# Attention with layer norm on eight cores: q's first chunk by halves of the tokens, and other dummies among the first products

**Profiler page.** One profiled execution on the slowest core, in us unless ns is written; L12 is line 12 of the kernel. 1 busy time (PEld: TensorE's weight loads), 2 busy tenths in 40 slices (PEclk: granted clock), 3 DMA queues, 4 the chain that ended last, 5 costly groups with the idle time before them and its releaser, 6 DMA issues.

```text
span 114.9 us, 3402 instructions; the slowest of 8 cores (113.5 to 114.9 us)
## 1 busy us (share of the span) xinstructions
PE 107.4 (93%) x1454; PEld 86.5 (75%) x1454; DVE 78.6 (68%) x113; ACT 65.5 (57%) x107; POOL 50.0 (44%) x59
## 2 busy tenths in 40 slices
PE   7689999999999999999999999999999999899930
PEld 5445888888887888888888788878888887678920
DVE  0175338098939999997836988998997853505471
ACT  4141625369450075259880079936699559984961
POOL 1000000000000775779999699358987730061430
PEclk9999999999999999999999999999999999999996
DMA  2699899981000079898320022300026112442225
GB/s 88 177 234 249 294 305 261 362 251 70 0 6 0 6 86 66 126 371 300 86 69 6 0 56 68 72 0 6 6 69 181 27 27 70 110 173 91 91 91 183
DMA packets 9183, 13.60 MB, mean 118 GB/s; under 512 B 1360, under 2 KB 3920, under 8 KB 9168
## 3 DMA queue, kind: packets, MB, share of 16 engines
q1 hardware_dynamic: 8736, 12.99, 41.9%
q10 hardware_dynamic: 432, 0.39, 1.0%
HBM read 9.18 MB, written 2.10 MB: 98 GB/s over the span
## 4 chain that ended last, share of the span: by engine, by line
PE 84%; DMA 6%; SPq 5%; DVE 1%; issue 1%; ACT 1%; ACTq 0%
PE ps_r L798 14%; PE ps_r L799 13%; PE ps_r L800 13%; PE ps_r L914 6%; PE ps_r L918 6%; PE ps_r L915 6%; PE ps_s L878 5%; SPq L271 4%; DMA x_raw<-in_xT 4%; PE ps_r L897 4%; PE ps_r L813 3%; PE ps_r L818 3%; PE ps_r L823 3%; PE ps_s L813 3%; PE ps_s L818 2%; PE ps_s L823 2%
## 5 line engine op out<-in xcount | busy, mean ns | idle before, releaser
L342 POOL TENSOR_TENSOR x_raw<-x_raw,row_max 128x1024 f32<-128x1024 f32 x8 | 15.6, 1960 | 38.1 <-DVE row_max L639 38.1
L464 ACT COPY w_stage<-w_stage 32x512 f32<-32x512 f32 x32 | 19.7, 616 | 3.2 <-PE ps_r L897 2.3
L349 POOL TENSOR_TENSOR x_raw<-x_raw,row_inv 128x1024 f32<-128x1024 f32 x8 | 15.6, 1947 | 5.3 <-DVE row_inv L645 5.3
L914 PE MATMUL ps_r<-wo_hi,oT_hi 128*128 128x512 f32 (+1 forms) x36 | 13.2, 373 | 0.0
L454 ACT ACTIVATE x_raw<-x_raw 128x1024 f32<-128x1024 f32 x8 | 8.5, 1062 | 8.1 <-POOL x_raw L342 8.0
L915 PE MATMUL ps_r<-wo_lo,oT_hi 128*128 128x512 f32 (+1 forms) x36 | 12.9, 367 | 0.0
L798 PE MATMUL ps_r<-wv_hi,x_hi 128*128 128x512 f32 x32 | 12.9, 404 | 0.0
L799 PE MATMUL ps_r<-wv_lo,x_hi 128*128 128x512 f32 x32 | 12.5, 390 | 0.0
L800 PE MATMUL ps_r<-wv_hi,x_lo 128*128 128x512 f32 x32 | 12.5, 389 | 0.0
L633 DVE TENSOR_TENSOR x_raw<-ps_s,no_edge 128x1024 f32<-128x1024 f32 x8 | 9.5, 1204 | 3.3 <-PE ps_s L878 3.3
L655 DVE STREAM_TRANSPOSE w_stage<-x_raw 128x1024 f32<-128x1024 f32 x8 | 9.8, 1219 | 2.3 <-POOL x_raw L349 2.3
(11 more groups left out here) (84 smaller groups left out, 232.8 us busy)
## 6 DMA issues: line engine op xcount, KB each, us to landing
resid<-in_x SPq DMA_DIRECT2D x4, 512.0 KB, 12.0
w_stage<-w_stage SPq DMA_DIRECT2D x32, 64.0 KB, 2.0
x_raw<-in_xT SPq DMA_DIRECT2D x7, 256.0 KB, 8.2
out<-resid SPq DMA_DIRECT2D x7, 256.0 KB, 2.2
w_stage<-in_Wk SPq DMA_DIRECT2D x4, 256.0 KB, 8.1
w_stage<-in_Wv SPq DMA_DIRECT2D x4, 256.0 KB, 7.7
x_raw<-in_Wo SPq DMA_DIRECT2D x4, 256.0 KB, 5.5
w_stage<-in_Wq SPq DMA_DIRECT2D x3, 256.0 KB, 8.5
```

What stands on the lines that cost most here:

```text
L342: nc.gpsimd.tensor_tensor(scores[p % SB], scores[p % SB], row_max[:, p % SB, :].unsqueeze(2).to_broadcast([P, HEADS, NODES]), ALU.subtract ...
L349: nc.gpsimd.tensor_tensor(scores[p % SB], scores[p % SB], row_inv[:, p % SB, :].unsqueeze(2).to_broadcast([P, HEADS, NODES]), ALU.mult).th ...
L464: nc.scalar.copy(probsT[p % 2][quadrant(b, h), h], blocksT[p % 2][quadrant(b, h), h]).then_inc(diag_copied, 1)
L914: nc.tensor.matmul(bank, hi[:, c], w_hi["o"][:, c, cols], start=c == 0, stop=False)
```

**Timings so far.**

- time, median of 3 runs: 117.05 us (116.85 to 117.38)
- profiled execution: own time, span of the slowest core: 116.69 us, 114.9 us
- span of the eight cores: 113.5 to 114.9 us
- busy share of the span: TensorE, its weight loads: 93%, 75%
- VectorE, ScalarE, GpSimd: 68%, 57%, 44%
- chain that ended last: TensorE, DMA, queue of SyncE: 84%, 6%, 5%
- TensorE busy, 35 to 65 us and 65 to 95 us: 30.00 of 30.00 us, twice
- TensorE busy, 95 to 108 us: 12.47 of 13.00 us

**Computes.**

```python
q, k, v = heads(x @ Wq + bq), heads(x @ Wk + bk), heads(x @ Wv + bv)   # x: (128, 64, 512), 16 heads of 32
scores = jnp.einsum('bhqd,bhkd->bhqk', q, k) / sqrt(32)
scores = jnp.where(adj[:, None] == 0, -jnp.inf, scores)
out = jnp.einsum('bhqk,bhkd->bhqd', softmax(scores), v)
return layernorm(x + out @ Wo + bo)                                     # float32
```

**Patch.** q's first chunk gets a function of its own, `first_q_chunk`: for each half of the tokens (256) and each half of Wq's columns it makes the products of the high parts and then those with x's low part, eight products of 256 columns for each half of the tokens; the four products with Wq's low part stay at 512 columns. VectorE makes the matching pieces in `first_pieces`: a half of Wq's high part, then the low part of x for one half of the tokens, twice, then Wq's low part. There is no dummy among q's products; in k's first chunk one of 104 columns stands behind the first and one behind the second group. `x_lo_ready` counts one more from then on. Besides, the order of jobs on the queue of SyncE, on GpSimd, ScalarE and VectorE is changed in many places, for the whole kernel; the jobs are the same.

```diff
@@ -34,7 +34,7 @@
     LAST = PAIRS - 1
     WARM_UP = 14
     WARM_UP_COLS = 104
-    RAMP_COLS = 160
+    RAMP_COLS = 96
     HALF = D // 2
 
     x_v = x.rearrange("b n d -> (b n) d")
@@ -190,6 +190,10 @@
 
             return g * CH + c + HG
 
+        def x_lo_count(g, c):
+
+            return g * CH + c + HG
+
         def tokens(p):
             return slice(p % GP * P, (p % GP + 1) * P)
 
@@ -321,8 +325,8 @@
             transpose_across(2)
             transpose_across(3)
             transpose_across(4)
+            transpose_across(5)
             store(0)
-            transpose_across(5)
             transpose_across(6)
             transpose_across(7)
             store(1)
@@ -382,35 +386,35 @@
             shift(1)
             divide(0)
             divide(1)
+            add_output_bias(0)
+            add_output_bias(1)
             shift(2)
-            add_output_bias(0)
             shift(3)
-            add_output_bias(1)
+            divide(2)
+            divide(3)
+            shift(4)
             add_output_bias(2)
...
@@ -506,45 +510,45 @@
             split_hi_first_chunk()
             weight_hi("k", 0)
             split_hi(0, 1)
+            weight_hi("k", 1)
             split_hi(0, 2)
-            weight_hi("k", 1)
+            split_hi(0, 3)
             weight_hi("k", 2)
-            split_hi(0, 3)
+            weight_hi("k", 3)
             split_hi(1, 0)
             split_hi(1, 1)
             split_hi(1, 2)
             weight_hi("v", 0)
-            weight_hi("v", 1)
+            q_to_sbuf(0)
             split_hi(1, 3)
-            weight_hi("k", 3)
-            q_to_sbuf(0)
...
@@ -595,6 +599,17 @@
                 nc.vector.tensor_tensor(x_lo[:, g, c, :], x_raw[:, g, c, :], x_hi[:, g, c, :].bitcast(F32),
                                         ALU.subtract).then_inc(x_lo_ready, 1)
 
+            def first_pieces():
+
+                for i, cols in enumerate(in_parts("q", 0)):
+                    ts = slice(i * HOST_GN, (i + 1) * HOST_GN)
+                    dve.wait_ge(w_part_in("q", 0, i), 16)
+                    nc.vector.tensor_copy(w_hi["q"][:, 0, cols], staged["q"][:, 0, cols]).then_inc(w_hi_ready["q"], 1)
+                    dve.wait_ge(x_hi_ready, i + 1)
+                    nc.vector.tensor_tensor(x_lo[:, 0, 0, ts], x_raw[:, 0, 0, ts], x_hi[:, 0, 0, ts].bitcast(F32),
+                                            ALU.subtract).then_inc(x_lo_ready, 1)
+                weight_lo("q", 0)
+
             def mark_missing_edges():
                 dve.wait_ge(adj_in, 16)
                 nc.vector.tensor_scalar(no_edge[:], adj_sb, 0, NEG, ALU.is_equal,
@@ -695,87 +710,85 @@
                 nc.vector.tensor_scalar(resid[:, LAST, cols], resid[:, LAST, cols], mean_var[:, 0:1],
                                         rstd[:, LAST:], ALU.subtract, ALU.mult).then_inc(last_normed, 1)
 
-            weight_hi("q", 0)
-            weight_lo("q", 0)
-            split_lo(0, 0)
+            first_pieces()
             weight_lo("k", 0)
             split_lo(0, 1)
             weight_hi("q", 1)
+            weight_lo("k", 1)
+            weight_hi("q", 2)
             weight_lo("q", 1)
-            weight_hi("q", 2)
-            weight_lo("k", 1)
             weight_hi("q", 3)
             weight_lo("q", 2)
+            split_lo(0, 2)
             weight_lo("k", 2)
-            split_lo(0, 2)
             split_lo(0, 3)
+            split_lo(1, 0)
+            split_lo(1, 1)
             weight_lo("q", 3)
-            weight_lo("v", 0)
+            split_lo(1, 2)
+            weight_lo("k", 3)
             transpose_biases()
             mark_missing_edges()
-            split_lo(1, 0)
-            split_lo(1, 1)
-            weight_lo("k", 3)
-            split_lo(1, 2)
-            weight_lo("v", 1)
             split_lo(1, 3)
             first_k_to_sbuf(0)
...
@@ -799,21 +812,40 @@
                 nc.tensor.matmul(dst, l_hi, r_lo, start=False, stop=False)
                 return nc.tensor.matmul(dst, l_lo, r_hi, start=False, stop=c == CH - 1)
 
+            def first_q_chunk():
+
+                for g in range(HG):
+                    ts = slice(g * HOST_GN, (g + 1) * HOST_GN)
+                    for part, cols in enumerate(in_parts("q", 0)):
+                        ms = range(cols.start // P, cols.stop // P)
+                        pe.wait_ge(x_hi_ready, g + 1)
+                        pe.wait_ge(w_hi_ready["q"], part + 1)
+                        for m in ms:
+                            nc.tensor.matmul(ps_r[:, m, ts], w_hi["q"][:, 0, m * P:(m + 1) * P], x_hi[:, 0, 0, ts],
+                                             start=g == 0, stop=False)
+                        pe.wait_ge(x_lo_ready, g + 1)
+                        for m in ms:
+                            nc.tensor.matmul(ps_r[:, m, ts], w_hi["q"][:, 0, m * P:(m + 1) * P], x_lo[:, 0, 0, ts],
+                                             start=False, stop=False)
+                pe.wait_ge(w_lo_ready["q"], 1)
+                for m in range(CH):
+                    nc.tensor.matmul(ps_r[:, m, :], w_lo["q"][:, 0, m * P:(m + 1) * P], x_hi[:, 0, 0, :],
+                                     start=False, stop=False)
+
             def project_first(n, ps, c):
 
                 def breathe():
-                    if (n, c) == ("q", 0):
-                        nc.tensor.matmul(ps_s[:1, CH - 1, :RAMP_COLS], nc.const_aps.tensor(0.0, [P, 1]),
-                                         nc.const_aps.tensor(0.0, [P, RAMP_COLS]), start=True, stop=True)
-
-                parts = len(in_parts(n, c))
+                    if c == 0:
+                        nc.tensor.matmul(ps_r[:1, 0, :WARM_UP_COLS], nc.const_aps.tensor(0.0, [P, 1]),
+                                         nc.const_aps.tensor(0.0, [P, WARM_UP_COLS]), start=False, stop=False)
+
                 pe.wait_ge(x_hi_ready, x_hi_count(0, c))
+                pe.wait_ge(w_hi_ready[n], hi_count(n, c))
                 for m in range(CH):
-                    pe.wait_ge(w_hi_ready[n], hi_count(n, c) - parts + 1 + m * parts // CH)
                     nc.tensor.matmul(ps[:, m, :], w_hi[n][:, c, m * P:(m + 1) * P], x_hi[:, 0, c, :],
                                      start=c == 0, stop=False)
                 breathe()
-                pe.wait_ge(x_lo_ready, c + 1)
+                pe.wait_ge(x_lo_ready, x_lo_count(0, c))
                 for m in range(CH):
                     nc.tensor.matmul(ps[:, m, :], w_hi[n][:, c, m * P:(m + 1) * P], x_lo[:, 0, c, :],
                                      start=False, stop=False)
@@ -822,12 +854,11 @@
                 for m in range(CH):
                     nc.tensor.matmul(ps[:, m, :], w_lo[n][:, c, m * P:(m + 1) * P], x_hi[:, 0, c, :],
                                      start=False, stop=False)
-                breathe()
 
             def finish_first(n, ps, done):
 
                 c = CH - 1
-                pe.wait_ge(x_lo_ready, CH)
+                pe.wait_ge(x_lo_ready, x_lo_count(0, CH - 1))
                 pe.wait_ge(w_lo_ready[n], CH)
                 for m in range(CH):
                     cols = slice(m * P, (m + 1) * P)
@@ -921,7 +952,9 @@
             for _ in range(WARM_UP):
                 nc.tensor.matmul(ps_r[:1, 0, :WARM_UP_COLS], nc.const_aps.tensor(0.0, [P, 1]),
                                  nc.const_aps.tensor(0.0, [P, WARM_UP_COLS]), start=True, stop=True)
-            for c in range(CH - 1):
+            first_q_chunk()
+            project_first("k", ps_s, 0)
+            for c in range(1, CH - 1):
                 project_first("q", ps_r, c)
                 project_first("k", ps_s, c)
             finish_first("q", ps_r, q_done)
```

More of the change, by code:

```diff
@@ L302, in _ @@
                 load_weight("v", Wv, c)
-            sp.wait_ge(x_lo_ready, CH)
+            sp.wait_ge(x_lo_ready, x_lo_count(0, CH - 1))
             for c in range(CH):
@@ L384, in _ @@
             divide(1)
+            add_output_bias(0)
+            add_output_bias(1)
             shift(2)
-            add_output_bias(0)
             shift(3)
-            add_output_bias(1)
+            divide(2)
+            divide(3)
+            shift(4)
             add_output_bias(2)
-            divide(2)
             add_output_bias(3)
+            shift(5)
             add_output_bias(4)
             add_output_bias(5)
[L394 to L398, removed]
+            negate_mean(0)
             divide(4)
-            negate_mean(0)
-            negate_mean(1)
             inverse_deviation(0)
@@ L405, in _ @@
             shift(7)
+            negate_mean(1)
             divide(6)
             negate_mean(2)
+            negate_mean(3)
+            divide(7)
             inverse_deviation(1)
-            divide(7)
             inverse_deviation(2)
-            negate_mean(3)
+            inverse_deviation(3)
             negate_mean(4)
-            inverse_deviation(3)
+            add_output_bias(6)
+            add_output_bias(7)
```

(72 more changed lines are left out.)

**Effect.** Slower: a run takes 10.1% more time than it did.

The kernel after takes 129.12 us (median of 6 runs, 128.99 to 129.26), the kernel before beside it 117.19 us (116.85 to 117.87): a ratio of 1.101, 95% interval 1.097 to 1.105. It is 10% slower. In every one of its runs two to six of the eight cores had a lower TensorE clock than the others, not always the same ones; since all runs show it, it is the subject here and no disturbance that could be left out.

The account below looks back on a forecast made before the run. TensorE was taken to set the time, busy without a break from 10 to 95 us. Dummies removed 1.08, dummies added -0.57, earlier start 0.56, half widths -0.3 gave 0.8 us off: likeliest 116.25 us, range 115.5 to 117.3.

Parts of the forecast that it names:

- priced a dummy by the time that it takes: q's first chunk: removing three dummies of 0.36 us each saves 1.08 us of TensorE's time.
- the likeliest case: Whole kernel: 116.25 us, from a first stage 0.8 us shorter; faster by over 0.5% had a chance of 0.58.
- the way to the other side: First products: without dummies and with a new gap, a dozen slow down, costing 1.9 us; about 118.2 us; slower has 0.15.
- took the first products for slow: q's first chunk: the first products take 0.28 us each, against 0.22 some microseconds later.
- the 0.8 that the sum gave: First stage on TensorE: 1.08 - 0.57 + 0.56 - 0.3 = 0.8 us off.
- The loss by half width: q's twelve other half-width products: a weight load takes 0.167 us against 0.14 for half a product, 0.3 us lost together.
- 0.57 was reckoned: k's first chunk: two narrower dummies added, at 0.28 us each, cost 0.57 us.
- The 0.56 us of the earlier start: Start of q's products: four of 256 columns, two full ones' worth at 0.28 us, fit into the present wait.
- the wait of 1.47 us: TensorE before its first real product at 6.22 us: a wait of 1.47 us that early half-width products can fill.
- The order of the other engines, taken as neutral: Whole kernel: the reordered work of the engines other than TensorE was taken to change nothing in the time.

**Why the prediction was wrong.**

It forecast 116.25 us, 0.8 us less than before, and the change costs 12.

**What decided the time: the granted clock.** The change took three dummy products of zeros out from among the first products of q and put two narrower ones among those of k. The three look like waste, but they thinned out the first microseconds of real work. Without them TensorE runs all twelve products of q's first chunk in 3.2 us instead of 4.5, and 4.7 to 5.0 us behind the first one the clock granted to pairs of cores falls from 1.00 to 0.81 and stays there to the end. Each product of 512 columns then takes 0.262 us instead of 0.227; some 350 of the 364 on core 7 come behind the fall, which makes about 12 us. A core that fell takes 127.2 us where one that did not takes 114.4, on the same execution. The time is that of the slowest core, so one pair that falls is enough. Moving the dummies alone, in the kernel before, gave 129.14 us; putting them back, with all else of the change kept, gave 117.77 us, both beside 117.02 us for the kernel before on the same chip. So the move of the dummies is the main cause, shown from both sides. That it works by the denser start of q's products is argued and not shown: with short pauses in place of q's dummies, and none among k's, no run fell on a chip where 5 of 11 fell with neither and two dummies among k's, and a kernel with no dummies in either place was not run.

**The step that failed.** The prediction priced a dummy by the time that it takes (0.36 us) and put what it does to the clock at nothing in the likeliest case. It did name products that become slower once the dummies are gone as the way to the other side, but for a dozen products at twice their time, 1.9 us together, and gave slower a chance of 0.15. What happened is a milder slowing of nearly the whole kernel: 15% on each of some 350 products. A fall that lasts is not among its cases: the full clock of the kernel before (1.00 while TensorE worked) was carried over to the kernel after, though it hung on where the dummies stand.

**The reading that misled.** The prediction took the first products for slow, 0.28 us each against 0.22 later. Most of that was not theirs. With the dummies taken out and the clock kept, the first group of four took 1.03 us and the next two 0.91 each, as later ones do; what made each of the three about 1.13 us was mostly the dummy, which holds up the products next to it. So the dummies did more than their 0.36 us: 4.47 us for q's chunk less three groups of 0.91 leaves 1.74 us for three of them, 0.58 each.

**The sum at full clock**, seen on core 5, which kept its clock. q's first chunk, from its first product to k's, went from 4.47 to 3.04 us, a gain of 1.4, more than the 0.8 that the sum gave for dummies less half-width losses. The loss by half width, reckoned at 0.3 us from the time of a weight load, hardly came: two half products take 0.24 us, a whole one 0.227. k's chunk went from 2.85 to 3.83 us, a loss of 1.0 where 0.57 was reckoned (3.70 and 0.85 on core 4): a dummy of 104 columns costs (3.70 - 3 x 0.91) / 2, about 0.5 us, not the 0.28 that it takes in a row of its like, since here too it holds up the products next to it. Net of both: 0.45 us on core 5. On core 4, which waited 0.64 us for the second half of Wq, q's and k's chunks take 7.51 us, 0.19 more than before.

The 0.56 us of the earlier start was no steady gain: the wait of 1.47 us that it was read from is that of one core. In the same execution of the kernel before core 0 made its first real product at 4.83 us and core 2 at 5.71; after, core 7 made it at 5.71, when the warm-up dummies end, though its first halves were there at 5.2. The mean over the eight cores is 5.52 us before and 5.48 after.

**The order of the other engines, taken as neutral**, costs 0.5%: with it alone the kernel took 117.68 us, ratio 1.005 (1.002 to 1.008). So even at full clock little or nothing was to be had: the move of the dummies alone took 0.999 of the kernel before in the runs that kept their clock, the kernel after with zeros for x, which kept it too, took 116.98 us, and the two cores of the kernel after that kept it on real numbers span 114.4 us, as the eight of before do (113.5 to 114.9).

**What stays open.** Whether the missing dummies among q's products or the two new ones among k's bring the fall was not told apart. The lower clock needs none among k's: the kernel before fell in one of 37 runs, and on the chip with spells it and the kernel with pauses had the lower clock too, from 15 to 17 us on in the latter. But that the two have no part in the early fall is not shown. Why one chip lowers the clock for good in every run without the dummies, another in about half and a third in spells, with pauses as with dummies or a longer warm-up, was not found. That pauses serve as well as dummies is shown by no fall in 10 runs against 5 in 11 without either among q's products, which is likely and not certain. Which move in the order costs the 0.5% was not looked for.

**What to carry to other kernels.**

Before you take dummies or pauses out of the first microseconds of a dense kernel on all cores, or move them, ask what they do to the granted clock of everything behind them; here a clock of 1.00 to the end hung on them, and its loss cost 10%. Repeat the run, too: on one chip the same kernel fell in 5 runs of 11. Read the clock by core and by stretch, in the kernel after as in the kernel before, before any difference is looked for in the instructions. And price an instruction by the step between its neighbours' starts with and without it, on several cores, and not by its own duration or one core's wait.

**What the runs showed of the hardware.**

- The clock granted to TensorE fell from 1.00 (2.4 GHz) to 0.81, as a rule in pairs of cores (0 and 1, 2 and 3, 4 and 5, 6 and 7), 3.8 to 6.2 us behind a core's first real product in three profiled executions. On two of the three chips of the experiments it stayed there for the 115 us and more that were left. On the third the clock stood at 0.81 in spells and came back (with pauses in the place of the dummies from 18 to 32 us and from 51 to 64 us on one core); the kernel before took 120.9 us there instead of 117.
- Beside the number of products, what they multiply counts: with zeros for x the kernel after kept the full clock and took 116.98 us on the chip with spells, where all 28 runs of three other kernels on real numbers had the lower clock for a part of the time; on real numbers, on another chip, it took 129.12 us.
- How the work begins counts, and not only how dense it is later: all kernels run product behind product from 11 to 14 us on. Away from the chip with spells, those that took 4.45 us or more for q's first chunk, with none of their dummies among k's products, kept 1.00 while TensorE worked in 59 of 60 runs; those that took 2.84 to 3.83 us, with two dummies among k's, fell in 21 of 27.
- A longer warm-up with zeros does not prevent it: four of four runs fell, at 135.3 us.
- A dummy with a single column of weights between products of 128 x 128 costs more than it takes in a row of its like: with 104 columns about 0.5 us in place of 0.28, with 160 columns 0.58 us.
- The granted clock of the profile does not show all of the pace. On core 4 of the kernel with 42 dummies ahead it is 1.00 from the first dummy on, but 14 of their instructions started between 1 and 3 us and 25 between 7 and 9.
